# Image tokens and the first image weights ahead of the first half of the value weights in one DMA queue

## The chip, the cores and the metric

The kernel runs on all 8 cores of one Trainium2 chip. Each core takes 4 of the 32 sequences, loads every weight for itself, and exchanges nothing with the other cores. The metric is the device time of the slowest core, in microseconds (us). The slowest core of the profiled execution is core 6; where no core is named, a row below is of core 6.

## The reference, cut to what matters

The block is cross attention, then self attention, then a feed-forward part, each added to its input after a layer norm. The change touches the start of the cross attention alone:

```python
q_in = x @ Wq + _lora(x, q_down, q_up, q_alpha)
org_ctx, ipa_ctx = context[:, :-4, :], context[:, -4:, :]      # 252 tokens and 4 image tokens
k_in = org_ctx @ Wk + _lora(org_ctx, k_down, k_up, k_alpha)
v_in = org_ctx @ Wv + _lora(org_ctx, v_down, v_up, v_alpha)
out = _attention(q_in, k_in, v_in) + _attention(q_in, ipa_ctx @ Wk_ipa, ipa_ctx @ Wv_ipa)
```

There are 16 heads of 64 columns, so Wq, Wk, Wv and the two image weights have 1024 columns each. A rank-32 product (the "lora" term) is added to Wq, Wk and Wv before they are used.

## The kernel before, in words

A core works on two tiles of 128 rows (two sequences each). All weights have two halves of 512 columns, and the first half of everything is loaded and prepared first. The engines run programs that are written out by hand; each engine takes its instructions strictly in the written order, and semaphores tie the engines together.

All loads are issued by SyncE on one DMA queue, in the order of lines 317 to 339: the input, the first context, the key half (load_half, L284), the low-rank factors (L280), the query half, the value half (a_wv), two small biases (b_bq, b_br, L328), the image tokens (ipaT, L329), and the image weights for the first half (w_ipa, load_ipa(0), L289, one load for keys and one for values). After these come the second halves.

What uses the loads that the change touches:

- VectorE: merge("k"), xnT_copy, keys_low, merge("q"), merge("v", 0) and merge("v", 1) (L770, they add the low-rank product to the loaded value half and wait for it), low_identity, values_low (L781, the low part of the split value weights), then maxima(0), which waits for the first scores.
- ScalarE: weight_high("k"), two key copies, weight_high("v", 0) (L493, the high part of the value weights, which waits for the two merges), and behind it query_copy(0) (L522), key_copy(2) (L508), image_copy(0) (L498), value_copy(0).
- TensorE: keys(0), keys(1), queries(0), keys(2) (L1156), image_products(0) (L1114, waits for the image tokens and image weights), values(0) (L1173, waits for values_low), image_keys(0), scores(0) (L1189), values(1), and then the loop over 16 pairs of heads.

So image_products(0) stands ahead of values(0) in TensorE's order. values(0) needs both the image products behind it and the whole preparation of the value half. The two biases are first read in the second stage, by VectorE's L877 and L887.

Of the kernel before, what the change touches and what calls it, by code (L numbers as in the profile page):

```python
# [84 lines left out]
def build(nc, d, out):  # L85
    ctx = ExitStack()
    with ctx:
        def sb(name, shape, dt=F32, scope=ctx):
            return scope.enter_context(nc.sbuf_tensor(name, shape, dt))

        def sem(name):
            return ctx.enter_context(nc.semaphore(name))
# [82 lines left out]
        with ExitStack() as scope:  # L175
# [10 lines left out]
            ipaT = sb("ipaT", [CP, CK, IMAGE], F32, scope)  # L186
# [36 lines left out]
        S = {n: sem(n) for n in names}  # L223
# [48 lines left out]
        def _(sp):  # L272
            def rows_of(w):
                return w.rearrange("(k p) n -> p k n", p=P)

            def load_lora(key, h):

                at = (h + 1) % 2 if key == "v" else h
                rows = slice(at * RH, (at + 1) * RH)
                sp.dma_start(factors[key][rows, :], d[f"lora_{key}"][rows, :]).then_inc(S[f"ld_lora_{key}{h}"], 16)  # L280

            def load_half(w, src, name, h):
                cols = slice(h * HALF, (h + 1) * HALF)
                sp.dma_start(w[:, :, cols], src[:, :, cols]).then_inc(S[f"ld_{name}{h}"], 16)  # L284

            def load_ipa(h):
                for a in range(2):
                    cols = slice(h * HALF, (h + 1) * HALF)
                    sp.dma_start(w_ipa[h][:, a], d["W_ipa"][:, a, :, cols]).then_inc(S[f"ld_ipa{h}"], 16)  # L289
# [33 lines left out]
            load_lora("q", 0)  # L323
            load_lora("v", 0)
            load_half(a_wq, rows_of(d["Wq"]), "q", 0)
            load_half(a_wv, d["Wv"], "v", 0)
            for t, key in ((b_bq, "b_bq"), (b_br, "b_br")):
                sp.dma_start(t[:], d[key]).then_inc(S["ld_bias"], 16)  # L328
            sp.dma_start(ipaT[:], d["ipaT"]).then_inc(S["ld_ipa0"], 16)  # L329
            load_ipa(0)  # L330
            load_lora("v", 1)
            load_lora("k", 1)
            load_half(a_wv, d["Wv"], "v", 1)
# [1294 lines left out]
```

## Time and profile before

| | us |
|---|---|
| median of 3 runs | 185.38 (183.37 to 188.49) |
| profiled execution, time | 184.13 |
| profiled execution, span of its slowest core | 182.3 |
| spans of the 8 cores | 177.5 to 182.3 |

| engine of core 6 | busy us | share of the span |
|---|---|---|
| TensorE matmul (PE) | 161.9 | 89% |
| VectorE (DVE) | 110.5 | 61% |
| ScalarE (ACT) | 75.9 | 42% |
| GpSimd (POOL) | 31.2 | 17% |

The shares are means over a start that loads weights, a long middle in which TensorE is nearly always busy, and an end with short dependent steps. The change lies in the first 28 us, so the stretch itself has to be read. The time is 1.8 us longer than the span of the slowest core.

### The profile page before, as it was taken

To read this page: it belongs to the slowest core of one execution; us is meant where nothing else is said; L and a number is where in the kernel's file an instruction comes from. 1 tells how busy PE (TensorE), PEld (TensorE's weight loads), DVE (VectorE), ACT (ScalarE), POOL (GpSimd) and SP (SyncE) were. 2 spreads that over 40 slices of the span, in tenths; PEclk is the share of its full clock that TensorE was granted. 3 is DMA by queue.
4 is the path that set the end of the run, shared out by engine and by line. 5 is a ranking of instruction groups with operands and counts; after the bars stand their busy time and mean duration, and the time that the engine had idled before them with its cause. 6 is when DMAs were issued, how large, how long until landed. Compare 5 with 4: busy or idle time off the path is not lost.

```text
span 182.3 us, 4388 instructions; the slowest of 8 cores (177.5 to 182.3 us)
## 1 busy us (share of the span) xinstructions
PE 161.9 (89%) x1771; PEld 111.8 (61%) x1772; DVE 110.5 (61%) x309; ACT 75.9 (42%) x182; POOL 31.2 (17%) x46
## 2 busy tenths in 40 slices
PE   5978779669999999999999999999989999888763
PEld 1334535435477767868688688886668975664321
DVE  1855602975283979999638443740338919756992
ACT  2021523541455555758634573352213344326431
POOL 2050000500051402335100000000600050011560
PEclk9999999985999999999999999999999999999999
DMA  5899999985800000000598025024203510000001
GB/s 131 204 196 188 218 276 262 239 221 157 314 5 2 0 6 1 0 4 0 164 277 320 3 69 165 4 110 74 53 4 119 97 27 2 0 5 0 0 2 58
DMA packets 14603, 18.12 MB, mean 99 GB/s; under 512 B 5579, under 2 KB 9939, under 8 KB 14582
## 3 DMA queue, kind: packets, MB, share of 16 engines
q1 hardware_dynamic: 14582, 17.84, 36.6%
q8 instruction: 14, 0.23, 0.5%
q14 instruction: 7, 0.06, 0.1%
HBM read 16.45 MB, written 1.32 MB: 97 GB/s over the span
## 4 chain that ended last, share of the span: by engine, by line
PE 59%; DVE 15%; issue 6%; SPq 6%; DMA 6%; ACT 5%; POOL 0%; DVEq 0%
PE bank L1173 10%; PE bank L1156 8%; PE bank L1227 7%; PE bank L1304 7%; DMA w_ipa<-in_W_ipa 6%; PE bank L1189 5%; PE bank L1220 5%; PE bank L1202 4%; PE bank L1140 3%; PE bank L1114 2%; PE bank L1333 2%; SPq L328 2%; DVE lg L899 2%; DVE hs L955 2%; DVE c_u L829 2%
## 5 line engine op out<-in xcount | busy, mean ns | idle before, releaser
L508 ACT ACTIVATE kT<-bank 128x504 f32<-128x504 f32 x16 | 9.4, 589 | 19.0 <-PE bank L1156 18.8
L1387 PE MATMUL bank<-fcrow,ones 128*128 128x512 bf16 x52 | 13.9, 417 | 2.1 <-POOL fcrow L462 2.1
L531 ACT ACTIVATE pr<-bank,negmax 128x252 f32<-128x252 f32 x32 | 14.6, 465 | 0.0
L515 ACT ACTIVATE v<-bank 128x512 f32<-128x512 f32 (+1 forms) x16 | 9.6, 598 | 11.3 <-PE bank L1173 11.3
L803 DVE TENSOR_SCALAR pr<-pr,rinv 128x252 f32<-128x252 f32 x32 | 13.2, 454 | 0.6
L809 DVE COPY oT<-bank 128x128 f32<-128x128 f32 x16 | 4.6, 287 | 13.6 <-PE bank L1220 13.6
L1220 PEld LDWEIGHTS bank<-pT,v 128*64 128x64 f32 x256 | 8.8, 137 | 5.2 <-issue 3.6
L426 POOL TENSOR_TENSOR w_q<-w_raw,w_unit 128x1024 bf16<-128x1024 f32 x4 | 7.7, 1920 | 20.9 <-DVE w_raw L853 20.9
L1387 PEld LDWEIGHTS bank<-fcrow,ones 128*128 128x128 bf16 x52 | 5.2, 105 | 9.8 <-issue 3.7
L1189 PE MATMUL bank<-kT,qT 64*64 64x256 f32 x128 | 9.6, 420 | 1.6 <-issue 1.0
L442 POOL TENSOR_TENSOR rstd<-var,minus_half 128x1 f32<-128x1 f32 x3 | 1.7, 555 | 54.3 <-DVE var L701 44.4
L1220 PE MATMUL bank<-pT,v 128*64 128x64 f32 x256 | 10.9, 228 | 0.0
L788 DVE TENSOR_REDUCE negmax<-bank 128x2 f32<-128x504 f32 x16 | 10.8, 672 | 0.0
L1173 PE MATMUL bank<-wv_hi,ctx_hi 128*128 128x512 f32 x16 | 8.2, 510 | 2.7 <-ACT v L515 2.7
L1202 PE MATMUL bank<-ident,pr 128*128 128x128 f32 x64 | 10.3, 286 | 0.0
L537 ACT ACTIVATE pT<-bank 128x512 f32<-128x512 f32 x16 | 9.5, 596 | 1.1 <-PE bank L1202 1.1
L1202 PEld LDWEIGHTS bank<-ident,pr 128*128 128x128 f32 x64 | 8.0, 146 | 2.2 <-issue 0.5
L420 POOL COPY kT<-kipa 128x8 f32<-128x8 f32 x16 | 2.9, 207 | 36.0 <-ACT kipa L504 31.0
L787 DVE TENSOR_REDUCE negmax<-bank 128x2 f32<-128x8 f32 x16 | 2.6, 160 | 10.4 <-PE bank L1189 10.4
L1227 PE MATMUL bank<-b_wp,b_oT 128*128 128x256 f32 x32 | 7.8, 386 | 1.0 <-ACT b_oT L587 1.0
L1156 PE MATMUL bank<-ctx_hi,wk_hi 128*128 128x512 f32 x16 | 8.0, 500 | 0.7 <-ACT kT L508 0.7
L1227 PE MATMUL bank<-a_wo,oT 128*128 128x256 f32 x32 | 8.1, 392 | 0.4 <-DVE oT L809 0.4
(163 smaller groups left out, 369.1 us busy)
## 6 DMA issues: line engine op xcount, KB each, us to landing
w_ipa<-in_W_ipa SPq DMA_DIRECT2D x4, 384.0 KB, 11.7
ctx_raw<-in_ctxT SPq DMA_DIRECT2D x2, 512.0 KB, 9.6
a_wk<-in_Wk SPq DMA_DIRECT2D x2, 512.0 KB, 9.2
a_wq<-in_Wq SPq DMA_DIRECT2D x2, 512.0 KB, 11.1
a_wv<-in_Wv SPq DMA_DIRECT2D x2, 512.0 KB, 11.3
a_wo<-in_Wo SPq DMA_DIRECT2D x1, 1024.0 KB, 14.2
w_raw<-in_w_fc SPq DMA_DIRECT2D x1, 1024.0 KB, 7.6
w_raw<-in_w_proj SPq DMA_DIRECT2D x1, 1024.0 KB, 9.7
```

Source lines behind the costliest of these rows:

```text
L515: act.activation(v[j // G % 2][0:m, j % G, :], v_bank[0:m, :], ACT.Copy).then_inc(S["v_done"], 1)
L531: m = act.activation(pr[q][:, b, 0:ORG], s_view[q][:, b, 0:ORG], ACT.Exp, bias=negmax[q][:, 0, b:b + 1], accum_out=sums[q][:, 0, b:b + 1])
L788: dve.tensor_reduce(negmax[q][:, 0, :], s_view[q][:, :, 0:ORG], AX.X, ALU.max, negate=True)
L803: dve.tensor_scalar(pr[q][:, b, 0:ORG], pr[q][:, b, 0:ORG], rinv[q][:, 0, b:b + 1], None, ALU.mult)
L1156: m = pe.matmul(k_bank[:], w, c[:], start=(k == 0), stop=(k == len(parts) - 1))
L1173: m = pe.matmul(v_bank[:], c[:, at], w, start=(k == 0), stop=(k == len(parts) - 1))
L1189: m = pe.matmul(s_view[hh][b * T:(b + 1) * T, p, :], q[head, b, :], key[head, b, :], start=True, stop=True)
L1202: m = pe.transpose(pt_bank[:, n * P:(n + 1) * P], pr[i % 2][:, b, j * P:(j + 1) * P], ident[:])
L1220: m = pe.matmul(pv_bank[k * DH:(k + 1) * DH, b * T:(b + 1) * T], v[n % 2][:, 2 * b + j, col:col + DH], pT[i % 2][:, 2 * k + j, b * T:(b + ...
L1227: m = pe.matmul(dst[:, 0:D], o[:, k].rearrange("p b n -> p (b n)"), w[:, k, :], start=(k == 0), stop=(k == PAIRS - 1))
L1304: m = pe.matmul(dst[b * T:(b + 1) * T, n * T:(n + 1) * T], w[:, k, col:col + DH], bxnT[:, k, b * T:(b + 1) * T], start=(k == 0), stop=(k = ...
L1387: pe.matmul(spare[:], ones[:], fcrow[:, 0:512], start=True, stop=True)
```

## The change: the order of four loads

The load of the image tokens and the two loads of the first image weights move from behind the value half and the two biases to ahead of them. Nothing is added or taken away, and no wait changes its condition.

```diff
             load_half(a_wq, rows_of(d["Wq"]), "q", 0)
+            sp.dma_start(ipaT[:], d["ipaT"]).then_inc(S["ld_ipa0"], 16)
+            load_ipa(0)
             load_half(a_wv, d["Wv"], "v", 0)
             for t, key in ((b_bq, "b_bq"), (b_br, "b_br")):
                 sp.dma_start(t[:], d[key]).then_inc(S["ld_bias"], 16)
-            sp.dma_start(ipaT[:], d["ipaT"]).then_inc(S["ld_ipa0"], 16)
-            load_ipa(0)
             load_lora("v", 1)
```

## Rows read from the trace of the kernel before

**Rows 1.** The page, part 4: the chain that ended last, by engine.

```profile
PE 59%; DVE 15%; issue 6%; SPq 6%; DMA 6%; ACT 5%; POOL 0%; DVEq 0%
```

**Rows 2.** That chain in order of time: start us, us, what.

```profile
12.59 10.56 DMA w_ipa<-in_W_ipa
23.19 1.91 PE bank L1114 x8
```

**Rows 3.** Timeline, SyncE's issues: start us, us, engine line op out<-in xcount.

```profile
6.42 0.62 SPq L284 DMA_DIRECT2D a_wv<-in_Wv  x1
7.08 1.63 SPq L328 DMA_DIRECT2D b_bq<-in_b_bq  x1
8.75 1.34 SPq L328 DMA_DIRECT2D b_br<-in_b_br  x1
10.13 1.39 SPq L329 DMA_DIRECT2D ipaT<-in_ipaT  x1
11.57 1.56 SPq L289 DMA_DIRECT2D w_ipa<-in_W_ipa  x2
```

**Rows 4.** DMA issues from 5.5 to 7.05 us: size, us to landing.

```profile
a_wv<-in_Wv SPq DMA_DIRECT2D x1, 512.0 KB, 12.5
```

**Rows 5.** Timeline, VectorE and ScalarE; in brackets idle time before and its releaser.

```profile
18.94 1.41 DVE L770 SCALAR_TENSOR_TENSOR a_wv<-bank,alpha,a_wv 128x512 f32<-128x512 f32 x2 [0.76 <-DMA a_wv<-in_Wv]
...
20.38 1.06 ACT L493 ACTIVATE wv_hi<-a_wv 128x1024 fp32r<-128x1024 f32 x1 [1.43 <-DVE a_wv L770]
...
21.35 0.58 ACT L522 ACTIVATE qT<-bank 128x512 f32<-128x512 f32 x1
21.47 1.23 DVE L781 TENSOR_TENSOR wv_lo<-a_wv,wv_hi 128x1024 fp32r<-128x1024 f32 x1 [0.99 <-ACT wv_hi L493]
...
21.82 0.58 ACT L508 ACTIVATE kT<-bank 128x504 f32<-128x504 f32 x1
...
25.15 0.59 ACT L498 ACTIVATE image<-bank 64x512 f32<-64x512 f32 x1 [2.74 <-PE bank L1114]
```

**Rows 6.** Timeline, TensorE, around the image products.

```profile
21.12 0.39 PE L1156 MATMUL bank<-ctx_re,wk_lo 128*128 128x512 f32 x1
...
23.19 1.91 PE L1114 MATMUL bank<-w_ipa,ipaT 96*32 96x512 f32 x8 [1.69 <-DMA w_ipa<-in_W_ipa]
...
25.04 0.50 PE L1173 MATMUL bank<-wv_hi,ctx_hi 128*128 128x512 f32 x1
...
27.78 1.09 PE L1189 MATMUL bank<-kT,qT 64*64 64x256 f32 x16 [0.97 <-issue]
```

**Rows 7.** The page, part 2: GB/s of core 6 in 40 slices of 4.56 us.

```profile
GB/s 131 204 196 188 218 276 262 239 221 157 314 5 2 0 6 1 0 4 0 164 277 320 3 69 165 4 110 74 53 4 119 97 27 2 0 5 0 0 2 58
```

**Rows 8.** Stretches: length, PE to POOL busy us, PEclk, DMA, GB/s; core 6, then 4.

```profile
20.00:28.00 8.00, 5.34 (x30) 2.74 (x32) 1.71 (x3) 3.33 (x6) 0.32 (x2) 1.00 1.06 258
32.00:40.00 8.00, 4.94 (x17) 2.57 (x15) 6.81 (x13) 4.57 (x10) 2.77 (x3) 0.97 1.02 247
40.00:44.00 4.00, 3.86 (x17) 2.81 (x21) 3.55 (x11) 0.60 (x1) 0.00 (x0) 0.50 0.39 90
...
32.00:40.00 8.00, 4.79 (x18) 2.72 (x18) 6.84 (x10) 3.80 (x11) 2.77 (x3) 1.00 0.82 195
```

**Rows 9.** The cores: span, mean granted clock of TensorE as a share of full.

```profile
core 4: 177.5 us, clock 1.000
core 5: 179.7 us, clock 0.981
core 6: 182.3 us, clock 0.981
```

**Rows 10.** Timeline, TensorE's first value product on core 4, then on core 5.

```profile
23.36 0.50 PE L1173 MATMUL bank<-wv_hi,ctx_hi 128*128 128x512 f32 x1
...
23.38 0.50 PE L1173 MATMUL bank<-wv_hi,ctx_hi 128*128 128x512 f32 x1
```

## The prediction

> **What bounds the kernel now.** I read the chain of waits first, to see whether the moved loads lie on the path that sets the end. They do: TensorE carries most of the chain [rows 1], but its early part runs through the second load of the image weights, issued at 12.59 us and landing 10.56 us later, at 23.15 us; the image products then start at once [rows 2]. From there to the end the chain is mostly TensorE, so what the first value product gains or loses is expected to stay.
>
> Next comes TensorE's timeline around that point. keys(2) ends at 21.12 + 0.39 = 21.51 us, TensorE then waits 1.69 us for the image weights, works on the image products from 23.19 to 25.10 us, and starts values(0) at 25.04 us (the pipelined ends overlap a little) [rows 6]. This wait of 1.69 us is the most that an earlier landing can return.
>
> The third view asks what else values(0) needs. The value half is issued at 6.42 us and lands 12.5 us later, at 18.92 us [rows 3, 4]. Its preparation is a series on two engines: the two merges start at 18.94 us, ScalarE's high part follows at 20.38 us, and VectorE's low part runs from 21.47 to 22.70 us [rows 5]. From landing to the end of the preparation that is 22.70 - 18.92 = 3.78 us, with no gap over 0.03 us between the steps. So in the kernel before, the value weights are ready 25.04 - 22.70 = 2.34 us ahead of their use. That is the slack that the change spends.
>
> **The change part by part.** *The image loads land earlier.* They no longer stand behind the value half (512 KB) and the biases (9 KB). All of them are in one queue, and landings follow the order of issue: the value half at 18.92 us, the image loads at 23.15 us. The 4.23 us between the two landings were used for 24 + 2 x 384 = 792 KB of image data and 9 KB of biases. Taken back to where the value half was in service, the image weights should land between 19 and 21 us, before keys(2) ends at 21.51 us: even at the 196 GB/s of the third slice [rows 7] the 512 KB ahead of them were worth 2.7 us, and 23.15 - 2.7 = 20.5 us. The image products then start at about 21.5 us, on the heels of keys(2), and end at 21.5 + 1.91 = 23.4 us. The wait of 1.69 us is gone. Taken alone this is worth 1.69 us.
>
> *The value half lands later.* 792 KB now go ahead of it. The nearest row is the spacing of the two landings: 4.23 us for 801 KB, so 4.23 x 792 / 801 = 4.18 us, which gives 18.92 + 4.18 = 23.1 us, practically where the image weights landed before. The bounds: at the fastest slice of the whole page, 320 GB/s, 792 KB (0.811 MB) take 2.5 us; at the slowest of slices 2 to 6, 188 GB/s, they take 4.3 us [rows 7]. I take 4.18 us, because it is measured on the same loads at the same time of the kernel, and I keep 2.5 and 4.3 us as ends.
>
> The Trainium skill's page "DMA: Bandwidth & Descriptors", section Specifications, speaks for a smaller delay: it gives a core about 358 GB/s from HBM. By that page an estimate for the 0.811 MB is 2.3 us, which the slack would just absorb; the slices of the first 27 us show at most 276 GB/s [rows 7].
>
> *What waits for the later value half.* The merges are next on VectorE; behind them stand only low_identity, values_low and maxima(0), which wait for later work anyway. On ScalarE the high part blocks query_copy(0) and key_copy(2), 0.58 us each, and image_copy(0), 0.59 us [rows 5]. With the landing at 23.1 us the high part runs from 24.6 to 25.6 us, the three copies end by about 25.6 + 3 x 0.59 = 27.4 us, and the low part ends at 23.1 + 3.78 = 26.9 us. values(0) can start at 26.9 us and takes about 1.4 us, to 28.3 us. The three copies are done by then, so scores(0), which needs them, is late by no more than values(0) is. If the copies took 0.9 us longer, they would be the next bound.
>
> *The sum at that place.* values(0) starts at max(23.4, 26.9) = 26.9 us instead of 25.04 us: 1.86 us later. In short, 4.18 us of delay less 2.34 us of slack, and the 1.69 us of wait are not lost but moved, from before the image products to behind them, with 1.86 us on top.
>
> *SyncE and the rest.* SyncE issues the same loads with the same instructions; only their order differs. With the three image issues first, at most 1.39 + 1.56 us plus gaps as now [rows 3], the value half is issued at about 9.5 us, still some 13 us before it lands, so a backlog hides the issue time; if the queue ran empty, the 3 us would count. The second halves keep the same bytes ahead of them and land as before, so they are no earlier bound. The biases land a few us later; their readers are in the second stage, far behind. I cost these at nothing. Nothing later in the chain waits for a load that would take up a delay of 2 us: the chain from 23 us on is carried by the compute engines [rows 1, 2].
>
> The sum: 184.13 + 1.86 = 186.0 us against the profiled execution's own time, that is 1.0% above it and 0.3% above the median of 185.38 us. A measurement of this kernel can tell about 2% (3.7 us) from no change.
>
> **The rivals.** *The value half is hardly late, and the wait is won.* This is one mechanism: the queue moves the 792 KB faster than it did. It turns into a gain from the point where the value half lands before 25.04 - 3.78 = 21.26 us, a delay under 2.34 us, or 347 GB/s. The full gain, 184.13 - 1.69 = 182.4 us, needs a landing by 23.4 - 3.78 = 19.6 us. Against it: no slice of the page reaches 347 GB/s [rows 7]. For it: a landing is that of the last packet, the page counts 16 DMA engines, and a changed order might bring the slowest one forward. With the 2.5 us bound the time would be 184.3 us. Chance 0.17, time 182.4 to 184.3 us.
>
> *TensorE's clock falls in the stretch that becomes emptier.* In 32 to 40 us core 6's TensorE was busy 4.94 of 8 us, and the granted clock then fell to 0.50, which is 1.2 of 2.4 GHz; core 4 with 4.79 of 8 us kept 1.00 [rows 8]. So at such a share the fall may or may not come. In 20 to 28 us core 6 has 5.34 us busy [rows 8]; with values(0) late by 1.86 us about 3.5 us are left, under both. That is the point from which it decides: near 4.8 to 4.9 of 8 us the rows go either way, under it I expect falls on some cores. The price is read from two cores whose first value products start together, at 23.36 and 23.38 us [rows 10]: core 4 without the fall spans 177.5 us, core 5 with it 179.7 us [rows 9], a difference of 2.2 us. The time would be 186.0 + 2.2 = 188.2 us, slower by 2.2% against the profiled execution. Against it: at 20 to 28 us the clock stayed at 1.00 before, and a fall there could take the place of the one at 40 us rather than add to it. Chance 0.28. The Trainium skill's page "TensorE: Matmul & The Clock Gate", Part 1, says that the throttled state is the default and that activity releases it; by that rule the emptier stretch is the risk, and the trace agrees with a fall to 0.50 behind the thin stretch [rows 8].
>
> *The order of issue does not decide the landings.* Then neither load moves, and the time stays at 184.1 us. Against it stand the landings in order, 4.23 us apart. Chance 0.08.
>
> **How the numbers follow.** The forecast of 186.0 us has 0.47, the gain 0.17, the clock 0.28, no effect 0.08. The range is 183.3 to 188.5 us: upward it takes in the clock's 188.2 us, downward the no-effect case and the upper part of the gain. Left out are about half of the gain (0.08) and the part of the clock's case with more than one price (0.1). Faster by over 2% means under 181.7 us, below even the full gain: 0.03. Slower by over 2% means over 187.8 us against the profiled execution or 189.1 us against the median; a little under half of the clock's case: 0.13. Within 2%: 0.84.
>
> **What would show it.** In the changed profile the image products should follow keys(2) with no wait at about 21.5 us on the slowest core. The merges of the value half should start at about 23.1 us with an idle time in front of them that the load of a_wv ends, and values(0) at about 26.9 us, with TensorE idle some 3.5 us before it. The chain should run through the load of a_wv and the preparation instead of the image weights. The prediction is wrong if the merges start before 21.3 us, if scores(0) is no later than 27.8 us, or if the delay at values(0) is not found at the end of the span.

## The result, and the profile after

The changed kernel takes 188.29 us in the median against 185.2 us of the kernel before beside it. The comparison gives a ratio of 1.0218 (95% interval 1.0169 to 1.0267), about 4 us: the kernel has become slower, but whether by more than 2% stays open. The forecast was 186.0 us; the time is close to that of the rival with the clock (188.2 us). The ratio counts only executions in the chip's faster state and so is not the ratio of the two medians (1.017), and the profiled execution (187.85 us, its second die 1.3% longer at a lower clock) is not among them, but the slowest cores of those that count show the same low clocks, 0.95 to 0.97.

The cores of the changed kernel: span, mean granted clock of TensorE.

```profile
core 0: 182.6 us, clock 0.981
...
core 3: 179.0 us, clock 0.988
...
core 5: 186.1 us, clock 0.952
```

The page before had its lowest clocks at 0.98 [rows 9 show two of them]. Now the spread of the cores is 7 us, and the long ones are those with the low clock. The chain that ended last on core 5, in order of time (start us, us, what):

```profile
9.99 11.05 DMA a_wv<-in_Wv
23.59 1.24 DVE wv_lo L781
24.87 2.50 PE bank L1173 x5
28.73 1.98 PE bank L1189 x16
```

Where the chain of before ran through the image weights [rows 2], it now runs through the value half and its preparation. The last two rows carry the second news: the five matmuls of the first value product take 2.50 us, where the same five took 1.36 us in the chain before:

```profile
25.10 1.36 PE bank L1173 x5
```

The timeline of core 5 of the changed kernel shows how it comes to that:

```profile
20.65 0.39 PE L1156 MATMUL bank<-ctx_re,wk_lo 128*128 128x512 f32 x1
20.96 1.91 PE L1114 MATMUL bank<-w_ipa,ipaT 96*32 96x512 f32 x8
21.06 1.41 DVE L770 SCALAR_TENSOR_TENSOR a_wv<-bank,alpha,a_wv 128x512 f32<-128x512 f32 x2 [4.18 <-DMA a_wv<-in_Wv]
...
22.50 1.06 ACT L493 ACTIVATE wv_hi<-a_wv 128x1024 fp32r<-128x1024 f32 x1 [3.78 <-DVE a_wv L770]
...
23.59 1.23 DVE L781 TENSOR_TENSOR wv_lo<-a_wv,wv_hi 128x1024 fp32r<-128x1024 f32 x1 [0.99 <-ACT wv_hi L493]
...
24.87 0.79 PE L1173 MATMUL bank<-wv_hi,ctx_hi 128*128 128x512 f32 x1 [2.00 <-DVE wv_lo L781]
```

The image products follow keys(2) without a wait, as the change meant. VectorE stands idle for 4.18 us in front of the merges until the value half lands, the preparation takes its 3.8 us, and TensorE waits 2.00 us in front of the first value product. That product starts at 24.87 us, 1.49 us later than on this core before [rows 10]. Its first matmul takes 0.79 us; before it took 0.50 us [rows 6]. The stretches of core 5, and below them of core 3 (length, busy PE to POOL, granted clock, DMA share, GB/s):

```profile
24.00:28.00 4.00, 3.04 (x9) 1.99 (x9) 0.82 (x1) 1.59 (x5) 0.00 (x0) 0.60 1.04 246
28.00:32.00 4.00, 3.27 (x19) 2.04 (x20) 0.83 (x3) 0.17 (x2) 0.32 (x2) 0.50 0.76 125
32.00:36.00 4.00, 4.00 (x15) 1.61 (x14) 0.76 (x2) 1.60 (x6) 0.00 (x0) 0.62 1.01 242
```

```profile
24.00:28.00 4.00, 3.03 (x27) 1.97 (x26) 0.83 (x3) 0.71 (x2) 0.32 (x2) 1.00 0.95 207
28.00:32.00 4.00, 4.00 (x20) 2.11 (x18) 2.39 (x7) 2.59 (x8) 0.00 (x0) 1.00 0.86 177
```

On core 5 the clock falls to 0.50 (1.2 of 2.4 GHz) as the gap ends and stays there for some 10 us. The 16 small matmuls of the first scores take 1.98 us there, against 1.09 us before [rows 6]. Core 3, with a gap of only 0.59 us, keeps 1.00. The next key product of core 5, keys(3), comes at 35.09 us; before it came at 29.58 us on this core (first row after, second row before):

```profile
35.09 0.50 PE L1156 MATMUL bank<-ctx_hi,wk_hi 128*128 128x512 f32 x1
...
29.58 0.50 PE L1156 MATMUL bank<-ctx_hi,wk_hi 128*128 128x512 f32 x1
```

So 1.5 us of delay at the first value product have become 5.5 us ten microseconds later. In this execution the early fall shows on cores 2, 4, 5, 6 and 7, whose gaps in front of the first value product are 1.62 to 2.14 us, and not on cores 0, 1 and 3, whose gaps are 0.55 to 1.07 us (core 1 has a short fall of 3.4 us at 16 us, ahead of this place). The kernel before had no fall ahead of 36 us on any core. The fall of before, at 37 to 46 us, is there besides.

### The profile page after: what moved, and what is told of

The parts are those of the page before. It is cut to its first block, busy times and chain, and to the rows that moved or that the text cites. A ratio compares the mean times of both kernels' runs of the same rounds, so it can differ in the third digit from the quotient of the medians.

```text
span 186.1 us, 4389 instructions; the slowest of 8 cores (179.0 to 186.1 us)
## 1 busy us (share of the span) xinstructions
PE 167.2 (90%) x1772; PEld 114.0 (61%) x1772; DVE 110.5 (59%) x309; ACT 75.8 (41%) x182; POOL 31.1 (17%) x46
## 4 chain that ended last, share of the span: by engine, by line
PE 59%; DVE 16%; issue 8%; DMA 6%; SPq 5%; ACT 5%; POOL 0%; DVEq 0%
PE bank L1173 10%; PE bank L1156 7%; PE bank L1227 7%; PE bank L1304 6%; DMA a_wv<-in_Wv 6%; PE bank L1189 5%; PE bank L1220 5%; PE bank L1202 4%; PE bank L1140 3%; PE bank L1333 2%; DVE lg L899 2%; SPq L289 2%; DVE hs L955 2%; DVE c_u L829 2%; PE bank L1095 1%
## 5 line engine op out<-in xcount | busy, mean ns | idle before, releaser
L1387 PE MATMUL bank<-fcrow,ones 128*128 128x512 bf16 x52 | 15.0, 444 | 2.0 <-POOL fcrow L462 2.0
L1173 PE MATMUL bank<-wv_hi,ctx_hi 128*128 128x512 f32 x16 | 8.8, 547 | 3.7 <-DVE wv_lo L781 2.0
L1189 PE MATMUL bank<-kT,qT 64*64 64x256 f32 x128 | 10.3, 446 | 1.4 <-issue 0.8
```

Of the source, the lines that this page charges most:

```text
L1173: m = pe.matmul(v_bank[:], c[:, at], w, start=(k == 0), stop=(k == len(parts) - 1))
L1189: m = pe.matmul(s_view[hh][b * T:(b + 1) * T, p, :], q[head, b, :], key[head, b, :], start=True, stop=True)
L1387: pe.matmul(spare[:], ones[:], fcrow[:, 0:512], start=True, stop=True)
```

## The experiments

The ratios are to the kernel before in the same comparison. The last two columns are worked out from the spans of the cores: the mean over the 8 cores, and the mean of the slowest core. Single executions differ by some us, so the mean over cores is the steadier number; the time follows the slowest.

| kernel | median us | ratio (95% interval) | mean core us | slowest core us |
|---|---|---|---|---|
| before | 184 to 185.3 | 1 | 179.8 | 181.8 |
| changed | 188.29 | 1.0218 (1.0169 to 1.0267) | 183.6 | 186.7 |
| e1 changed, early gap filled | 186.01 | 1.0083 (1.0042 to 1.0124) | 182.1 | 184.0 |
| e2 half of the move | 184.72 | 1.0003 (0.9945 to 1.006) | 180.0 | 182.5 |
| e3 before, idle added | 189.88 | 1.0277 (1.0206 to 1.0347) | 185.1 | 187.4 |
| e4 before, late gaps filled | 184.59 | 1.004 (0.9986 to 1.0095) | 179.7 | 182.4 |
| e5 before, all later gaps filled | 182.1 | 0.9889 (0.9836 to 0.9941) | 179.0 | 180.3 |
| e6 changed, all gaps filled | 184.64 | 1.0025 (0.9985 to 1.0066) | 180.8 | 182.4 |
| e7 before, other order on TensorE | 183.74 | 0.9947 (0.9902 to 0.9992) | 179.1 | 181.1 |
| e8 e7 with e5's fillers | 182.25 | 0.9903 (0.9868 to 0.9938) | 178.6 | 180.2 |
| e9 e3, idle filled | 188.37 | 1.0251 (1.0187 to 1.0316) | 184.1 | 186.4 |
| e10 changed, later gaps filled only | 185.75 | 1.012 (1.0059 to 1.018) | 181.3 | 184.0 |

A filler is a matmul of constants into a bank that is free at that time; its result is not used. The kernel before already has 52 of them at other places; the numbers below count those that were added.

**e1, the gap filled.**

```diff
             image_products(0)
+            keep_busy(8, bank[2])
             values(0)
```

> The changed kernel with 8 filler matmuls on TensorE between the image products and the first value product, in the gap of 1.6 to 2.1 us that the late value half leaves on cores 2, 4, 5, 6 and 7. Theory (the late value half costs 1.5 to 1.9 us, and the emptier TensorE then loses its clock, which costs 2 to 4 us more on the cores where it falls): the fall to half clock between 24 and 35 us is gone, the first value product still starts about 1.5 us later than in the kernel before, and the time is 186 to 187 us, a ratio to the kernel before of 1.005 to 1.012. Rival (the clock falls there for another reason, or the delay alone grows along the chain): the ratio stays at 1.02.

It came out as the theory had it: 1.0083. Core 5 of this run, timeline and stretches:

```profile
22.58 1.90 PE L1387 MATMUL bank<-fcrow,ones 128*128 128x512 bf16 x8
...
25.23 0.50 PE L1173 MATMUL bank<-wv_hi,ctx_hi 128*128 128x512 f32 x1 [0.74 <-DVE wv_lo L781]
```

```profile
24.00:28.00 4.00, 2.29 (x16) 1.24 (x14) 1.18 (x1) 2.06 (x5) 0.32 (x2) 1.00 1.09 250
28.00:32.00 4.00, 4.00 (x32) 2.20 (x33) 1.26 (x4) 1.54 (x6) 0.00 (x0) 1.00 0.86 105
```

The first value product is as late as in the changed kernel (25.23 us), and still the clock stays at 1.00 and its first matmul takes 0.50 us. No core shows a fall before 37 us. The useful work, the loads and every wait are those of the changed kernel, so the early fall comes from the idle TensorE and not from the loads. The two ratios differ by 1.0218 - 1.0083 = 1.35%, 2.5 us (1.3 to 3.7 us, an estimate from their intervals), the mean cores by 1.5 us. Not all of it need be the clock: in the two profiles the first value product of e1 comes 0.5 us earlier in the mean of the cores (25.15 against 25.66 us).

**e2, half of the move.** The image tokens and the image weights for keys go ahead of the value half; those for values stay behind the biases.

```diff
             load_half(a_wq, rows_of(d["Wq"]), "q", 0)
+            sp.dma_start(ipaT[:], d["ipaT"]).then_inc(S["ld_ipa0"], 16)
+            sp.dma_start(w_ipa[0][:, 0], d["W_ipa"][:, 0, :, 0:HALF]).then_inc(S["ld_ipa0"], 16)
             load_half(a_wv, d["Wv"], "v", 0)
...
-            sp.dma_start(ipaT[:], d["ipaT"]).then_inc(S["ld_ipa0"], 16)
-            load_ipa(0)
+            sp.dma_start(w_ipa[0][:, 1], d["W_ipa"][:, 1, :, 0:HALF]).then_inc(S["ld_ipa0"], 16)
```

> Only the image tokens and the image weights for keys (408 KB) go ahead of the value half; the image weights for values stay behind the biases. Theory (a slack of 2.34 us between the ready value weights and the first value product is spent first): the value half lands 2.1 us later, the image products still wait for their second load and end as before, the first value product starts within 0.3 us of the kernel before, no new fall of the clock, ratio 0.995 to 1.005. Rival (every KB ahead of the value half costs alike): half of the 1.5 to 1.9 us, and with it part of the fall, ratio 1.005 to 1.012.

As the theory had it: 1.0003, and no early fall on any core. Core 5 (the line numbers are one higher here):

```profile
19.74 1.41 DVE L771 SCALAR_TENSOR_TENSOR a_wv<-bank,alpha,a_wv 128x512 f32<-128x512 f32 x2 [2.49 <-DMA a_wv<-in_Wv]
...
22.27 1.23 DVE L782 TENSOR_TENSOR wv_lo<-a_wv,wv_hi 128x1024 fp32r<-128x1024 f32 x1 [0.99 <-ACT wv_hi L494]
...
24.10 0.50 PE L1174 MATMUL bank<-wv_hi,ctx_hi 128*128 128x512 f32 x1
```

The value weights are ready at 22.27 + 1.23 = 23.50 us and are used at 24.10 us: the slack is nearly spent, and nothing is paid yet. In the mean of the 8 cores the value half lands 4.2 us behind the query half, against 2.7 us in the kernel before and 5.9 us in the changed one, worked out from the landings in the three traces. So 408 KB moved ahead cost 1.5 us of landing, and 792 KB cost 3.2 us, counted from the query half; counted from the start of the span it is 2.0 and 4.65 us (19.16 and 21.82 against 17.17 us).

**e3, idle time in the kernel before.**

```diff
             image_products(0)
+            pe.wait_ge(S["ld_k1"], 16)
             values(0)
```

> The kernel before with its order of loads, but the first value product also waits for the second key half, which lands at 24.3 to 27.9 us, so that TensorE idles 2 to 3 us at the same place. Theory (idle TensorE there brings the clock down): the delay of 2 to 3 us plus a fall to half clock between 24 and 36 us on several cores, 189 to 192 us, ratio 1.02 to 1.04. Rival (the new order of loads, not the idle time, brings the clock down): the delay alone, 187 to 188 us, ratio 1.011 to 1.016, no fall before 36 us.

1.0277, and the fall to half clock at 25 to 30 us on 7 of 8 cores, with the order of loads untouched. Core 7, TensorE's timeline and its stretches:

```profile
21.01 1.91 PE L1114 MATMUL bank<-w_ipa,ipaT 96*32 96x512 f32 x8
24.85 0.80 PE L1173 MATMUL bank<-wv_hi,ctx_hi 128*128 128x512 f32 x1 [1.93 <-DMA a_wk<-in_Wk]
```

```profile
24.00:28.00 4.00, 3.04 (x9) 1.99 (x9) 0.00 (x0) 0.61 (x2) 0.00 (x0) 0.60 1.06 333
28.00:32.00 4.00, 3.29 (x19) 2.04 (x20) 0.83 (x3) 0.15 (x1) 0.32 (x2) 0.50 0.92 197
```

The rows are nearly those of core 5 of the changed kernel: a gap of 1.93 us at this place is enough.

**e9, that idle time filled.**

```diff
             image_products(0)
+            keep_busy(12, bank[2])
+            pe.wait_ge(S["ld_k1"], 16)
             values(0)
```

> The run in which the first value product of the kernel before waits for the second key half, now with 12 filler matmuls (about 2.6 us) in that wait. That run had a ratio of 1.028, its first value product came at 26.3 us in the mean of the cores (23.6 us in the kernel before), and 7 of 8 cores showed a fall to half clock at 25 to 30 us. Theory (idle time of TensorE costs the delay and the clock besides): no fall before 36 us, the delay of 2.7 us is left, ratio 1.011 to 1.017. Rival (the delay itself is what costs): ratio 1.024 to 1.03 again.

The part on the clock held, the part on the time did not. No core shows a fall between 24 and 36 us, but the ratio is 1.0251, in the rival's range and not at 1.011 to 1.017, and its interval overlaps that of e3. The mean core gained 1.0 us on e3 (184.1 against 185.1), not the 2 to 3 us expected. At keys(3) the gain is there: it comes at 32.5 us in the mean of the cores against 35.4 us in e3 and 29.8 us in the kernel before, so at this point only the delay of 2.7 us is left. Core 4 of this run, early and late:

```profile
28.00:32.00 4.00, 3.02 (x24) 1.84 (x26) 0.00 (x0) 0.71 (x2) 0.32 (x2) 1.00 0.63 111
...
154.00:158.00 4.00, 1.82 (x9) 1.26 (x7) 3.86 (x9) 2.23 (x4) 0.00 (x0) 1.00 0.01 2
158.00:162.00 4.00, 3.98 (x12) 3.04 (x12) 1.46 (x3) 0.60 (x1) 0.00 (x0) 0.57 0.00 0
```

The early stretch keeps 1.00, but in the second stage TensorE is busy only 1.82 of 4 us at 154 to 158 us, waiting for VectorE (3.86 us busy), and its clock falls there. Five of the 8 cores show this second fall, one in e3. So some 2.9 us are won at keys(3) and 1.0 us at the end; the late falls are where a part of it may have gone, but no run here shows that.

**e4 and e5, the later falls.** The last two added lines are in e5 alone.

```diff
                     values(2)
+                    pe.wait_ge(S["lora_merged"], nth("v", 3))
+                    keep_busy(7, pv_bank)
                     values(3)
+                    keep_busy(2, pv_bank)
                     lora_product("q", 2)
                     lora_product("q", 3)
+                    keep_busy(4, pv_bank)
...
             b_project(0, 0)
+            pe.wait_ge(S["fcrow_done"], 16 * 3)
+            keep_busy(6, bank[6])
             b_transposes(1, 0)
```

> The kernel before with 13 filler matmuls in the three gaps of TensorE between 33.8 and 40 us (7, 2 and 4), ahead of the fall that the kernel before shows at 37 to 46 us on 7 of 8 cores. Theory (TensorE's idle time brings the clock down, and a fall of some 7 us costs 2.2 us): the fall is gone on most cores and the time is 182 to 183.5 us, ratio 0.983 to 0.992. Rival (the fall has another cause, and the fillers hold up the work behind them): ratio 1.00 to 1.01.

The first part held, the gain did not come: the fall at 37 to 46 us is gone on all 8 cores, and the ratio is 1.004, in the rival's range. Core 7 of e4:

```profile
40.00:44.00 4.00, 4.00 (x32) 1.72 (x31) 3.06 (x12) 0.94 (x2) 0.00 (x0) 1.00 0.45 108
150.00:154.00 4.00, 1.55 (x10) 1.09 (x9) 3.83 (x8) 1.85 (x5) 0.00 (x0) 0.99 0.01 2
154.00:158.00 4.00, 4.00 (x42) 2.83 (x41) 1.49 (x4) 0.58 (x2) 0.00 (x0) 0.58 0.00 0
```

```profile
153.24 0.65 PE L1356 MATMUL bank<-ident,lg 128*128 128x128 f32 x4 [2.45 <-DVE lg L915]
```

TensorE starts the projection ahead of this row at 148.91 us (151.00 us on this core in the kernel before), then waits 2.45 us for VectorE's softmax (1.15 us before) and starts this row 0.8 us earlier than before (154.04 us): of 2.1 us won, the wait takes 1.3 us back. Four cores then lose the clock at 153 to 154 us for 3.4 us. That is why e5 fills this gap too.

> The kernel before with the 13 fillers of the run with late fillers, and 6 more in the second stage between the first half of an output projection and the transposes behind it, where TensorE waited 1 to 2.5 us for VectorE and where the clock then fell for 3.4 us on four cores. Theory (each fall of the clock is paid for): no fall on any core before the end, 181.5 to 183.5 us, ratio 0.980 to 0.992. Rival (what TensorE gains in the loop it gives back while it waits for VectorE's softmax in the second stage): ratio 0.995 to 1.005 although no core shows a fall.

With it the mean clock is 0.994 or more on every core of the profiled execution and the ratio is 0.9889, inside the theory's range. Most of this is the slowest core, 181.8 to 180.3 us; the mean core gains 0.8 us. That a part of what TensorE gains goes into waits for VectorE, as the rival said, is shown on core 7 of e4; that the rest is won because no core is caught by a fall is the likely reading, not shown by itself. This version is faster than both kernels, by 1.1% than the one before.

**e6 and e10, the changed kernel with the clock held.** e6 has e5's 19 fillers and e1's 8; e10 has the 19 alone.

> The changed kernel with the same 19 fillers and the 8 between the image products and the first value product, so that the clock should stay up throughout. Theory (of the 3 to 4 us that the change cost, 1.5 us are the late value half and the rest is the clock): 1.3 to 1.8 us over the kernel before with the same fillers, and below the changed kernel by 4 us or more. Rival (the delay is taken up later, and all of the cost is the clock): the same time as the kernel before with fillers, within 0.5 us.

> The changed kernel with the 19 later fillers but without the 8 between the image products and the first value product. With all 27 it took a ratio of 1.0025 and showed no fall. Theory (the gap in front of the first value product brings the clock down, whatever comes later): falls at 25 to 35 us are back on several cores, and with them 1.5 to 3 us, ratio 1.010 to 1.020. Rival (the later fall at 37 to 46 us is what costs, the early one is free): ratio 1.000 to 1.005.

e10 went with its theory. e6 went with it in kind and missed both sizes: by the medians it is 2.5 us over e5 (184.64 against 182.1), not 1.3 to 1.8 us, and 3.6 us below the changed kernel, not 4 or more; the rival, within 0.5 us of e5, is out. No core of e6 has a fall before the end, and still it is at 1.0025 / 0.9889 = 1.014 of e5, where the two differ in the order of loads and the 8 early fillers. The mean core is 180.8 against 179.0 us, so 1.8 us go with the late value half and those fillers, which run over: the first value product starts 0.4 us after its weights are ready in the mean of the cores. In the two profiles alone it starts 0.7 us later than in e5, and the mean span is 0.8 us longer. Without the 8 early fillers (e10) falls at 25 to 30 us are back on 3 of 8 cores, for instance on core 3 (first row) and not on core 0 (second row):

```profile
28.00:32.00 4.00, 3.17 (x23) 1.66 (x22) 0.15 (x2) 0.76 (x2) 0.32 (x2) 0.50 0.79 149
...
28.00:32.00 4.00, 4.00 (x22) 2.43 (x21) 2.37 (x6) 2.04 (x7) 0.00 (x0) 1.00 0.93 221
```

Their spans are 183.0 and 178.4 us. The mean core loses only 0.5 us to e6, the slowest 1.6 us: the early fall is a cost of some cores, and the time is that of the slowest of eight, which has a clock of 0.972 to 0.981 in all six executions.

**e7 and e8, another way to the same end.** If the first value product need not stand behind the image products, the image weights have time to land.

```diff
-            image_products(0)
             values(0)
-            image_keys(0)
-            scores(0)
+            image_products(0)
             values(1)
+            image_keys(0)
             lora_product("v", 2)
             lora_product("v", 3)
+            scores(0)
```

ScalarE's copies stand in the same new order.

> The kernel before with its order of loads; TensorE takes the first value product ahead of the image products, the second value product ahead of the image keys, and two low-rank products ahead of the first scores; ScalarE copies in that order. Theory (the value weights are ready 1.5 to 2.3 us before they are used, and the image weights land just in time behind the first value product): the first value product starts at 20.5 to 22.7 us, 1.7 to 2.3 us earlier, and the third key product 0.5 to 2 us earlier; ratio 0.988 to 0.997. Rival (the first scores come later and VectorE's softmax sets the pace from there): ratio 1.000 to 1.008.

> That order of TensorE together with the 19 fillers of the kernel before with fillers. Theory (the earlier first value product and the clock add up): 0.5 to 2 us below the kernel before with the same fillers, ratio to the kernel before 0.97 to 0.99. Rival (VectorE's steps set the pace): the same as the kernel before with fillers, within 0.5 us.

Core 6 of e7, TensorE's timeline:

```profile
22.10 0.39 PE L1156 MATMUL bank<-ctx_re,wk_lo 128*128 128x512 f32 x1
22.44 0.50 PE L1173 MATMUL bank<-wv_hi,ctx_hi 128*128 128x512 f32 x1
...
23.79 1.91 PE L1114 MATMUL bank<-w_ipa,ipaT 96*32 96x512 f32 x8
...
28.38 1.09 PE L1189 MATMUL bank<-kT,qT 64*64 64x256 f32 x16
```

The first value product starts at 21.8 us in the mean of the cores, 1.7 us earlier than before, and on core 6 no idle time is left up to the scores (on cores 0, 3 and 4 a wait of 0.4 to 1.3 us for the value weights is). But the first scores come 1.5 us later, and keys(3), expected 0.5 to 2 us earlier, comes at 29.8 us in the mean as before. e7 takes 0.9947, inside the theory's range but close to no change; e8 takes 0.9903, the same as e5 within the intervals, which is the rival's side. What the order gains at the start is not seen at the end once the clock is held.

## Why the prediction was right or wrong

**The image weights land early and their wait goes: right.** The image products follow keys(2) with no wait on all 8 cores. **That this is worth nothing by itself: right.** The value half ends last at this place.

**The delay less the slack: right. The size of the landing term: in the middle of cores that differ widely.** The step put 4.18 us on the 792 KB. From the start of the span, the value half lands 2.9 us later on core 6, for which the sum was made, 4.0 us on core 5 and 4.65 us in the mean of the profiled cores, where 1.45 us are shared by the query half ahead of it; in the other three traces with the changed order it lands 3.3 to 3.8 us later than before. The slack, 2.34 us on core 6, is 2.2 us in the mean. The first value product is later by 0.6 us on core 6, 1.5 us on core 5 and 0.9 to 2.1 us in the means of the four traces with the changed order (24.5 to 25.7 us against 23.6 us), where the step had 1.86 us. That it came out in the middle is partly luck. The step scaled a spacing by its bytes, on the premise that landings follow the order of issue, and the small loads do not: in the kernel before, b_bq landed at 17.40 us on core 6, ahead of the value half, which was issued before it and landed at 18.91 us. One sign of being wrong, merges before 21.3 us, came true on core 5, the slowest core now (21.06 us). Its bound was made from core 6's 25.04 us; on core 5 the first value product stood at 23.38 us before, so these merges are late all the same.

**The estimate by the Trainium skill's page "DMA: Bandwidth & Descriptors", section Specifications,** would have had the delay absorbed at 358 GB/s. The measured delay, 3.2 us behind the query half, is more than the slack of 2.2 us: 0.811 MB in 3.2 us are 253 GB/s, and the measurement decides.

**The clock: the step that failed.** The prediction expected falls on some cores, priced one at 2.2 us, and then gave that case 0.28 and left it out of the sum, which has no term for the clock. The metric is the slowest of eight cores. What happens on some of the cores decides the time, so the term belonged in the sum. The runs showed a fall of 6.8 to 10.2 us on 5 of 8 cores; e3 shows that idle time at this place is enough to bring it, and e1 and e6 that fillers in the gap keep it away. Its price in time is 2.5 us by the changed kernel against e1 and 1.7 us by e10 against e6, both clear of the noise; e3 against e9 gives 0.5 us, which is not. The argument against it, that a fall at 25 us might replace the one at 40 us, is refuted: 4 of the 5 cores with an early fall show the later one at full length too, the fifth for 3.4 us.

**The rival's 188.2 us met the measured 188.29 us by luck.** Its condition, some 3.5 us of busy time in 20 to 28 us, did not come about, and no gap was longer than 2.14 us where the prediction had 3.5 us. Core 2 of the changed kernel was busy for more, at full clock, and fell at 28.2 us:

```profile
20.00:28.00 8.00, 5.87 (x32) 3.25 (x31) 2.77 (x4) 3.02 (x6) 0.00 (x0) 1.00 1.07 261
```

Core 6 of the kernel before had less, 5.34 us [rows 8], and no fall here; core 0 of the changed kernel had 5.96 us, a gap of 1.07 us and no fall. So the busy time of this stretch does not tell the cores apart; the gap in front of the first value product does. And its price was read from a pair of cores that does not give it. Core 4 against core 5 before differ by 2.2 us [rows 9, 10], and by the later fall. But e4 took that fall away on all cores and gained nothing in the mean, and e5, with no fall before the end, gained 0.8 us. Why the later fall costs less is shown in part, on one core: the wait for VectorE in the second stage takes most of the gain back (e4, core 7).

**What stays open.** In the profiled execution the key half, issued ahead of everything that moved, landed at 11.5 us in the mean of the cores against 10.5 us before, and the query half at 16.0 against 14.5 us. In the other traces with the changed order the query half lands at 14.7 to 15.3 us, in those with the order of before at 14.3 to 14.8 us. Whether the order has a share in this cannot be said from these few traces.

## What to carry to other kernels

The loads on one queue were an exchange here: in the mean of the profiled cores the image weights landed 1.7 us earlier and the value half 4.65 us later. The load to bring forward is the one whose landing plus preparation ends last, not the one at which the engine is seen to wait. Count the preparation behind each landing (here 3.8 us for the value half, none for the image weights) before you read a wait as a cost. Where a wait leaves TensorE idle, price the fall of the clock that may follow it along with the wait, and with the slowest core in mind: here the fall behind some 2 us of idle time cost up to 2.5 us more. Fillers in the gap do not shorten the wait, but here they kept the fall away.

## What the runs showed of the hardware that was not expected

A gap of about 2 us in front of the first value product was enough for a fall to half clock of 7 to 10 us on most cores (e3, core 7: a wait of 1.93 us). In the three profiles with such gaps and no fillers in them (the changed kernel, e3 and e10), all 15 cores with a gap of 1.42 us or more show a fall behind it, one of them for only 3.4 us, and none of the 9 cores with 1.07 us or less does. The length of the wait is not all: some 2 us earlier, in front of the image products, waits of 1.69 us (kernel before, core 6 [rows 6]) and 1.96 us (e5, core 6) had no fall behind them. Why is not shown.

With the fall at 37 us filled away, one at 153 to 158 us came up on four cores (e4), where the kernel before had none in its profile. That the one makes way for the other is not shown, as single cores of e1, e2 and e7 have both.
